# Serial chains between the loops and at the end rebuilt (norms by halves, residual on TensorE, store by halves), third layer's first dot product on ScalarE

## The diff under test

- Norms: epsilon goes into ScalarE's Ln as a bias, and VectorE centres the values meanwhile; a Newton step has three instructions for four; the rectified result is handed to TensorE half by half.
- Second layer: denominators and the add of beta to `X` move into the loop (tiles 13 and 15); the output is added to `X` in the last multiply.
- Third layer, loop: the first product of the dot is taken by ScalarE, between `outer(t)` and `high(t)`.
- Third layer, end: scales go into the weights ahead (GpSimd); sums are copied unscaled, one half by VectorE from the half's own scatter end on, the other by ScalarE; copies and products go piece by piece; TensorE adds `X` into the result's PSUM by identity matmuls before the last scatter, and the norm reads PSUM.
- Fourth layer, start: the first two edge matmul groups start on the source table alone.
- Fourth layer, end: half of the node matmuls moves behind the last scatters; transposes, products, norm and store go by halves.

```diff
 (norms, VectorE)
                 chain(tt(t, y, y, ALU.mult))
-                chain(tt(t, t, v, ALU.mult))
-                chain(ts(t, t, -0.5, 1.5, ALU.mult, ALU.add))
-                chain(tt(y, y, t, ALU.mult))
+                chain(stt(t, t, -0.5, v, ALU.mult, ALU.mult))
+                chain(stt(y, t, 1.5, y, ALU.add, ALU.mult))
...
             def relu_norm(tag):
-                moments(tag, X)
-                for h in range(NH):
-                    last = ts(Hn[:, h], X[:, h], mv[:, h, 0:1], rs[:, 1, h:h + 1], ALU.subtract, ALU.mult)
-                chain(last)
-                ts(Hn[:], Hn[:], 0.0, None, ALU.max).then_inc(sem("h_ready"), 1)
+                moments(tag, lambda h: X[:, h])
+                for h in range(NH):
+                    last = ts(Hn[:, h], X[:, h], mv[:, h, 0:1], 0.0, ALU.subtract, ALU.max)
+                rsqrt(tag, last)
+                for h in range(NH):
+                    ts(Hn[:, h], Hn[:, h], rs[:, 1, h:h + 1], None, ALU.mult).then_inc(sem("h_ready"), 1)
...
 (affine_norm: the same order; beta is in X already)
-                    last = stt(src[:, h], src[:, h], rs[:, 1, h:h + 1], beta, ALU.mult, ALU.add)
-                chain(last)
-                return tt(X[:], X[:], src, ALU.add)
+                    last = stt(X[:, h], src[:, h], rs[:, 1, h:h + 1], X[:, h], ALU.mult, ALU.add)
+                return last
 (third layer, message on VectorE)
-                    ts(m[:, 1], x[:, 1], y[:, 0:1], None, ALU.mult).then_inc(sem("l2_dot"), 1)
+                    dve.wait_ge(sem("l2_first"), t + 1)
...
-                    stt(m[:, 1], x[:, 2], y[:, 1:2], m[:, 1], ALU.mult, ALU.add).then_inc(sem("l2_dot"), 1)
+                    stt(m[:, 1], x[:, 2], y[:, 1:2], l2_first[:, q], ALU.mult, ALU.add).then_inc(sem("l2_dot"), 1)
 (third layer, ScalarE)
+                def first_product(t):
+                    act.wait_ge(sem("l2_g_ps"), t + 1)
+                    act.activation(l2_first[:, t % 2], l2_bank(t)[:, F:2 * F], ACT.Copy,
+                                   scale=Yv[:, bass.ds(t, 1), 0]).then_inc(sem("l2_first"), 1)
...
                         outer(t, j % 2, not (start and j < 2))
+                        if t + 1 < T:
+                            first_product(t + 1)
                         high(t, j % 2, not (start and j < 2))
 (third layer, end, TensorE)
+                pe.wait_ge(sem("l2_msg"), T - 1)
+                pe.wait_ge(sem("f_ev"), T)
+                for h in range(NH):
+                    for k in range(4):
+                        src = X[:, h, 0:F] if k == 0 else X[:, h, F + k - 1:C:3]
+                        pe.matmul(bank(5 + h)[:, k * F:(k + 1) * F], ident[:], src, start=k == 0, stop=False,
+                                  skip_group_check=True)
                 scatter(T - 1, NG - 1, 1, G - 1, False, True)
...
+                for k in range(4):
+                    pe.wait_ge(sem("l2_SV"), k + 1)
+                    for h in range(NH):
+                        m = pe.matmul(bank(5 + h)[:, k * F:(k + 1) * F], SV[:, k, h * P:(h + 1) * P],
+                                      W2sv[:, min(k, 1)], start=False, stop=True, skip_group_check=True)
 (third layer, end, VectorE: the sums, and the residual)
-                dve.wait_ge(sem("l2_scat"), T)
...
-                    for k0, k1, scale in ((0, 1, c * Y0), (1, 2, c / float(np.sqrt(3.0))), (2, 5, c), (5, 8, c * Y0)):
-                        last = ts(l2_agg[:, h, k0:k1], a[:, k0:k1], scale, None, ALU.mult)
...
-                    stt(X[:, h, 0:F], a[:, 0], c, X[:, h, 0:F], ALU.mult, ALU.add)
-                    xv = X[:, h, F:C].rearrange("p (f i) -> p i f", i=3)
-                    last = stt(xv, a[:, 1:4], c, xv, ALU.mult, ALU.add)
+                dve.wait_ge(sem("l2_scat_h0"), 1)
+                for k in range(2):
+                    cp(l2_agg[:, 0, 4 * k:4 * k + 4].rearrange("p a b -> p (a b)"), bank(k)).then_inc(sem("l2_copies"), 1)
...
+                moments("n3", lambda h: bank(5 + h))
 (fourth layer, start, TensorE)
-                node_mm(5, h3T, LW).then_inc(sem("l3_tab_ps"), 1)
-                node_mm(1, h3T, LW, w0=KC).then_inc(sem("l3_tab_ps"), 1)
+                node_mm(1, h3T, LW).then_inc(sem("l3_tab_ps"), 1)
+                pe.wait_ge(sem("x_done"), 3)
+                node_mm(5, h3T, LW, w0=KC).then_inc(sem("l3_tab_ps"), 1)
...
                 pe.wait_ge(sem("l3_ready"), 1)
-                body(0, 0)
+                edge_src(0, 0, 0)
+                edge_src(0, 0, 1)
+                pe.wait_ge(sem("l3_ready"), 2)
+                edge_dst(0, 0, 0)
+                edge_dst(0, 0, 1)
 (fourth layer, end, TensorE)
                             pe.wait_ge(sem("l3b_x"), T - G)
-                            for h in range(NH):
-                                for k in range(KC):
-                                    pe.matmul(bank(4 + h), h3T[:, k, h * P:(h + 1) * P], LW[:, k, :],
-                                              start=k == 0, stop=False)
+                            node_in(0, 0, KC)
...
+                node_in(1, 0, 2)
+                pe.wait_ge(sem("l3_copies"), 1)
+                turn(0, agg3)
+                pe.wait_ge(sem("l3_copies_act"), 1)
+                turn(1, agg3)
+                node_in(1, 2, KC)
...
+                node_agg(0, 0, KC)
+                node_agg(1, 0, 2)
+                turn(0, UA[0])
+                node_agg(1, 2, KC)
+                node_out(0, 0, 2)
+                turn(1, UA[0])
+                node_out(0, 2, KC)
+                node_out(1, 0, KC)
 (the store)
-            sp.wait_ge(sem("x_done"), layers)
-            sp.dma_start(out, X[:]).then_inc(sem("out"), 16)
+            for h in range(NH):
+                sp.wait_ge(sem("x_done"), 4 + h)
+                sp.dma_start(out[:, h], X[:, h]).then_inc(sem("out"), 16)
```

More of the change, by code:

```diff
@@ L479, in onehot_T @@
                 return last
+            c = 1.0 / float(np.sqrt(2 * F))
+            pool.wait_ge(sem("in_l2_weights"), 80)
+            for w, scale in ((W1sv[:, 0, 0], c * Y0), (W1sv[:, 0, 1], c / float(np.sqrt(3.0))), (W1sv[:, 1, 0], c),
+                             (W1sv[:, 1, 1], c * Y0), (W2sv[:], 1.0 / float(np.sqrt(F)))):
+                pool.tensor_scalar(w, w, scale, None, ALU.mult).then_inc(sem("l2_scaled"), 1)
             if layers > 1:
@@ L703, in group @@
                             filter_evict(loop_tile(t - 1))
+                first_product(0)
                 group(0, 0, True, False)
@@ L760, in _ @@
                 act.preload_act_table_set("natural_log_exp_and_others")
-                norm("n3o")
+                for h in range(NH):
+                    norm_half(f"n3o{h}", h)
         @block.tensor
@@ L766, in transpose_nodes @@
             def transpose_nodes(tag, src, k0):
-                pe.wait_ge(sem("h_ready"), NORMS.index(tag) + 1)
-                for k in range(KC):
-                    for h in range(NH):
+                for h in range(NH):
+                    pe.wait_ge(sem("h_ready"), NORMS.index(tag) * NH + h + 1)
+                    for k in range(KC):
                         o = bank(k0 + k // 2)[:, (k % 2) * N + h * P:(k % 2) * N + h * P + P]
                         m = pe.transpose(o, src[:, h, k * P:(k + 1) * P], ident[:])
-                    if k % 2:
-                        m.then_inc(sem("turned_ps"), 1)
+                        if h and k % 2:
+                            m.then_inc(sem("turned_ps"), 1)
             def node_mm(k0, xT, w, nk=KC, w0=0, start=True, stop=True):
@@ L1063, in scatter @@
                                      start, stop)
+                        if stop and h == 0:
+                            m.then_inc(sem("l2_scat_h0"), 1)
                     m.then_inc(sem("l2_scat"), 1)
@@ L1105, in _ @@
                                       start=k == 0, stop=k == 1)
-                m.then_inc(sem("l2_V_ps"), 1)
-                pe.wait_ge(sem("l2_SV"), 1)
-                pe.wait_ge(sem("in_l2_weights"), 80)
-                for h in range(NH):
[L1110 to L1113, removed]
+                    m.then_inc(sem("l2_V_ps"), 1)
@@ L1129, in edge_in, with edge_dst @@
                     s = slice(m * P, (m + 1) * P)
[L1130 to L1134, removed]
-                    pe.matmul(bank(m), WEA[:, 0, s], EA[:, b], start=False, stop=False)
-                    pe.matmul(bank(m), WEA[:, 1, s], EB[:, b], start=False, stop=True).then_inc(sem("l3a_ps"), 1)
+                    for h in range(NH):
+                        for part in range(2):
+                            pe.matmul(bank(m), TAB[:, 0, part, h, s], ST[:, b, h], start=h + part == 0, stop=False)
+                    pe.matmul(bank(m), WEA[:, 0, s], EA[:, b], start=False, stop=False)
+                    pe.matmul(bank(m), WEA[:, 1, s], EB[:, b], start=False, stop=False)
+                def edge_dst(g, b, m):
+                    s = slice(m * P, (m + 1) * P)
+                    for h in range(NH):
```

(139 more changed lines are left out.)

121 lines of the change are left out of this document (69 added, 52 removed).

## The program it belongs to

```python
h = relu(layernorm(x)); x = x + L0(h)   # norm(adj) @ (h @ W.T + b)
h = relu(layernorm(x)); x = x + L1(h)   # attention over edges, + h, layernorm, gamma, beta
h = relu(layernorm(x)); x = x + L2(h)   # below
h = relu(layernorm(x)); x = x + L3(h)   # below

# L2 ("third layer"): per edge, s and v are the 1 + 3 parts of the gathered node
o0b = einsum('efi,ei->ef', vj, Yv) / sqrt(3)         # the dot product: three terms
m   = [sj*Y0, o0b, sj*Yv, vj*Y0] * W(edge)           # 8 x 128 per edge (w, t parts are unused)
agg = segment_sum(m, dst)                            # 256 x 1024
S   = (softplus(agg_s @ W1_s) - log 2) @ W2_s ;  V = (agg_v @ W1_v) @ W2_v ; return [S, V]

# L3 ("fourth layer")
hid = mish(concat(x[src], x[dst], edge_attr) @ W1 + b1)
agg = segment_sum(mish(hid @ W2 + b2), dst)
u   = mish(concat(x, agg) @ W3 + b3)
y   = x + u @ W4 + b4
return (y - mean) * rsqrt(var + 1e-5) * gamma + beta
```

## Baseline

| what | before |
|---|---|
| median of 3 runs | 978.22 us |
| profiled execution: its time / its span | 984.13 us / 982.3 us |
| granted TensorE clock, mean over the span | 0.969 |
| TensorE (PE) busy | 911.7 us (93%) |
| VectorE (DVE) busy | 674.0 us (69%) |
| ScalarE (ACT) busy | 445.9 us (45%) |
| chain that ended last | PE 81%, DVE 15%, ACT 2%, issue 1% |
| second layer's loop | about 165 to 282 us |
| third layer's loop | about 309 to 524 us |
| fourth layer's loop | about 564 to 950 us |

### Its profile

The page is one execution under the profiler, slowest core; times in us unless marked ns, Lnnn a source line. Parts: engine busy times, 40 slices in busy tenths (PEclk is TensorE's granted clock), DMA queues, the critical chain, the costliest instruction groups (busy, mean ns, idle before and its releaser), DMA issues.

```text
span 982.3 us, 13626 instructions
## 1 busy us (share of the span) xinstructions
PE 911.7 (93%) x5052; PEld 716.4 (73%) x5052; DVE 674.0 (69%) x1469; ACT 445.9 (45%) x793; POOL 191.0 (19%) x141
## 2 busy tenths in 40 slices
PE   4898997999977999999995799999999999999995
PEld 3666886888865887778664388888888888888852
DVE  8799975788786999999995555555454444554424
ACT  6435324555544677777662143333333333334311
POOL 1000003444461367766640000000000000000000
PEclk9989998999997999999999799999999999999998
DMA  8113222000002333633330200000000000030000
GB/s 281 44 66 133 94 85 97 17 17 9 10 22 93 117 120 114 212 120 122 93 106 13 73 22 12 11 12 11 11 12 11 11 11 12 12 139 1 1 1 21
DMA packets 27994, 58.11 MB, mean 59 GB/s; under 512 B 4404, under 2 KB 5012, under 8 KB 26776
## 3 DMA queue, kind: packets, MB, share of 16 engines
q1 hardware_dynamic: 27928, 57.24, 17.5%
HBM read 39.91 MB, written 17.32 MB: 58 GB/s over the span
## 4 chain that ended last, share of the span: by engine, by line
PE 81%; DVE 15%; ACT 2%; issue 1%; DMA 0%; DVEq 0%; SPq 0%; ACTq 0%
PE PS L786 15%; PE PS L787 15%; PE PS L1133 12%; PE PS L1150 6%; PE PS L1149 6%; PE PS L1148 6%; DVE MSG L1625 2%; PE PS L943 2%; PE PS L780 2%; PE PS L1136 1%; PE PS L1135 1%; PE PS L950 1%; PE PS L874 1%; PE PS L876 1%; PE PS L877 1%; PE PS L875 1%
## 5 line engine op out<-in xcount | busy, mean ns | idle before, releaser
L786 PE MATMUL PS<-MSG,EN 128*128 128x512 f32 x512 | 205.3, 401 | 8.4 <-DVE MSG L1625 7.4
L787 PE MATMUL PS<-MSG,EN 128*128 128x512 f32 x512 | 200.7, 392 | 0.0
L786 PEld LDWEIGHTS PS<-MSG,EN 128*128 128x128 f32 x512 | 96.6, 189 | 43.0 <-DVE MSG L1625 20.0
L1723 DVE TENSOR_TENSOR HT<-U,HT 128x512 fp32r<-128x512 f32 x64 | 44.3, 692 | 99.3 <-ACT U L744 99.3
L741 ACT ACTIVATE MSG<-U 128x512 fp32r<-128x512 f32 x64 | 40.5, 632 | 157.2 <-DVE U L1728 157.2
L787 PEld LDWEIGHTS PS<-MSG,EN 128*128 128x128 f32 x512 | 96.8, 189 | 19.1 <-issue 0.2
L1723 DVE TENSOR_TENSOR MSG<-U,MSG 128x512 fp32r<-128x512 f32 x64 | 44.3, 692 | 82.5 <-ACT U L744 82.5
L1148 PE MATMUL PS<-W2S,HT 128*128 128x512 f32 x256 | 99.6, 389 | 0.0
L1149 PE MATMUL PS<-W2S,HT 128*128 128x512 f32 x256 | 99.6, 389 | 0.0
L1150 PE MATMUL PS<-W2S,HT 128*128 128x512 f32 x256 | 99.6, 389 | 0.0
L477 POOL TENSOR_SCALAR ST<-src_row,node_col 128x512 fp32r<-128x512 uint8 x32 | 51.8, 1631 | 214.9 <-PE PS L950 150.0
(11 more groups left out here) (305 smaller groups left out, 1820.0 us busy)
## 6 DMA issues: line engine op xcount, KB each, us to landing
WN<-l_filter_w SPq DMA_DIRECT2D x64, 256.0 KB, 2.7
l_filter_w<-WN SPq DMA_DIRECT2D x32, 256.0 KB, 2.0
l_filter_w<-HT SPq DMA_DIRECT2D x32, 256.0 KB, 2.0
L<-in_ea64T SPq DMA_DIRECT2D x32, 128.0 KB, 2.8
EA<-in_ea20T SPq DMA_DIRECT2D x16, 192.0 KB, 2.6
LW<-in_L_W1ab SPq DMA_DIRECT2D x1, 2048.0 KB, 8.0
WN<-in_L_W SPq DMA_DIRECT2D x2, 1024.0 KB, 5.0
LW<-in_L_W SPq DMA_DIRECT2D x1, 2048.0 KB, 9.4
```

The costliest lines, as they stand in the source:

```text
L786: pe.matmul(o, lhsT, hi, start=start, stop=False, skip_group_check=skip)
L787: return pe.matmul(o, lhsT, lo, start=False, stop=stop, skip_group_check=skip)
L1723: tt(lo, l3_scratch(kind, n, j), f(hi), ALU.subtract).then_inc(sem(f"l3{kind}_lo"), 1)
```

## Forecast, written ahead of the run

VectorE and TensorE, nearly level, were taken to bound the third layer's loop, and the serial chain the stretches between loops and the end. Gains of 7, 5, 10, 5 and 4 us sum to 31, 29 kept: 949.0 us, range 941 to 959.

## Timing with the edit

The kernel now needs 2.8% less time.

The changed kernel takes 953.71 us (median of 4 runs, 952.95 to 953.91) where the kernel before takes 980.64 (4 runs, 977.05 to 984.32): ratio 0.9724, 95% interval 0.968 to 0.9767. It is 27 us faster; 949.0 was predicted, within 941 to 959.

What follows compares the result with a forecast made beforehand.

Steps and rivals of the forecast that it cites:

- The loop: Third layer's loop: moving the dot's first product from VectorE to ScalarE, which has room, gains 7 us together.
- The late tiles: Last 20 tiles of the third layer's loop: they lose what TensorE idles, 4 us.
- the tiles with filter work: Early tiles of the third layer's loop: bound by TensorE, so they gain only 3 us.
- The price that could have turned the outcome: Third layer's loop: ScalarE's first product delays the high copy 0.5 us or more in 64 tiles; 32 us lost, 980 us.
- First layers: Up to the third layer: shorter norm chains, and denominators and add onto X off the second layer's output, gain 5 us.
- 1 us each for the two earliest norms: First two norms: without epsilon add, two ScalarE steps and one of four Newton steps, halves handed over earlier, about 1 us each.
- Second loop to third: Third layer's end to fourth layer's loop: unscaled pipelined copies, residual in PSUM, shorter norm, hidden second table parts gain 10 us.
- the residual in PSUM takes four adds onto X away: Third layer's end: residual in PSUM saves four adds onto X, within the 10 us for that stretch; no size of its own.
- The end: Fourth layer's end: node matmuls moved behind the last scatters give 5 us, norm and store by halves 4 us.
- TensorE's part: Fourth layer's end: half the 6.87 us of node matmuls fills waits behind the last scatters, 5 us, if messages come 3.4 us earlier.
- the norm and store: Fourth layer's end: by halves they leave about 3.6 of 7.3 us of chain, without the 1.23 us add: 4 us.
- 31 less 2: Whole kernel: gains sum to 31 us, of which 29 are kept, since new waits appear where chains are cut.

## Afterwards

### Why the prediction was right, and which step missed

The main cause of the measured outcome is what the prediction named: serial chains between the loops and at the end that were shortened, and one VectorE operation less in each of the third layer's 64 tiles. With the first product alone put back on VectorE the changed kernel took 961.2 us, where the changed kernel itself, measured beside it, took 952.1 and the kernel before 979.3. So that move is worth 9.1 us in it, 7.9 of them seen in the loop, and all the rest of the change is worth the other 18 of the 27 us. The split depends on what is undone: with the first product alone moved in the kernel before, that kernel gained 4.6 us by the medians (974.3 beside 978.9).

**The loop: forecast 7 us, 9.2 in the traces, 7.9 by undoing it.** The late tiles went from 3.23 to 2.96 us as forecast, and the last 20 from 65.4 to 61.6 us, 3.9 for 4. The step that failed is that the tiles with filter work were bound by TensorE and so would give only 3 us; it rested on 588 matmuls that need 133 of 140 us, beside 132.75 us of VectorE. They were bound by VectorE: with the product back on it the tiles took 3.23, 3.23, 3.23, 3.42 us there too, TensorE issued 561 matmuls in 130 us against 573 without, and the first 47 of the 63 steps from tile to tile took 4.7 us longer. Now TensorE sets 3.17 us there (14 matmuls a tile at 0.227). The other 1.3 us of the 9.2 are luck: in the traced execution of the kernel before, TensorE had a granted clock of 0.54 in the loop's first 7.5 us, and one step took 4.63 us, which takes 3.27 with the product put back. The price that could have turned the outcome, the product on ScalarE holding up the high part in each tile by 0.5 us or more, didn't come: in the whole loop VectorE waited for a high part once, 0.4 us. It did wait for ScalarE's product, 4.7 us in 42 tiles, but in a stretch where TensorE sets the pace.

**First layers: forecast 5 us, 3.6 in the traces.** From the second layer's last low part to the third layer's first, where the second layer's output and the third layer's norm stand, the time went from 30.8 to 26.9 us, 3.9 less; some of it is clock, as the granted clock was 0.83 there and is 0.94. The step that failed is 1 us each for the two earliest norms: up to the second layer's first low part only 0.3 us was gained, and that stretch varies by 1.7 us between traces of one kernel. Moving the denominators and beta into the second layer's loop cost it 0.6 us (115.8 to 116.4 us), which was put at nothing.

**Second loop to third: forecast 10 us, 7.4 in the traces.** The failed step is "the residual in PSUM takes four adds onto X away", counted as a plain gain. The identity matmuls are 16 instructions, 2.67 us, and stand ahead of the last scatter, which they hold up by 2.4 us although its input is ready. With the residual back on VectorE the kernel took 950.4 us and not 952.1. The four adds that the move saves cost 1.65 us, and a norm that reads PSUM centres in 1.82 us where X in SBUF takes 0.87. By the Trainium skill, "VectorE: DVE Perf Modes", section "Why PSUM operands drop a tier", an operand in PSUM keeps a float32 operation from the mode that reads one tensor by both ports. The two rows agree with that, as far as four strided pieces against two whole ones can be compared. With these 1.6 us given back the stretch would still be 1 us short of the 10; no run tells which term that is.

**The end: forecast 9 us, 10.4 in the traces; the split was off.** TensorE's part, from the node products to the last product, went from 30.8 to 24.2 us, 6.6 for the forecast 5; the norm and store gave the rest, 3.8 for 4. But half of the node products moved behind the scatters, named as the source of the 5, is worth 2: with that half back in its place the kernel took 954.3 us and not 952.1. The other 4 to 5 us go with the order by halves, in which one half's products run while the other half is copied, goes through Mish and is transposed, so that TensorE waits for neither: before, it was idle for 4.0 of 22.2 us behind the last scatters, and now for nothing. No run undid that order alone, so this part rests on the two traces. Some of it is clock. In the kernel before 16 matmuls of one product took 8.84 us after such waits, 0.55 us each, at a granted clock of 0.92 over the stretch; in the changed kernel 12 took 5.15, 0.43 each, at 1.00. Of the two levels, 1.2 and 2.4 GHz, TensorE before fell to the lower one for a part of the end; 22.2 us at 0.92 is 1.8 us by estimate. The Trainium skill, "TensorE: Matmul & The Clock Gate", section "What's actually happening", says that the clock is held down by default and activity lifts it. The two stretches agree; that waits of 0.8 and 0.4 us left the clock at 1.00, with the node products put back, shows that not every wait costs it.

**The sum.** 7 + 5 + 10 + 9 = 31 less 2 gave 949.0; the traces give 9.2 + 3.6 + 7.4 + 10.4 = 30.6. That the two sums agree this well is luck: the loop and the end came out 2.2 and 1.4 us above, the first layers and the third layer's end 1.4 and 2.6 below, and some 3 us of the 30.6 (1.3 in the loop, 1.8 at the end by estimate) are TensorE's clock, which the forecast has no term for. The 3 to 5 us between the measured 952.1 and 953.7 us and the forecast are of another kind. 978.2 was the base of the forecast, while the 30.6 us are between spans of 982.3 and 951.7, and the traced execution of the kernel before is 3 to 6 us longer than its medians. The forecast's base and its rows were of different executions. The same shows with the first product alone moved in the kernel before: 4.6 us by the medians, where the loop is 9.5 us shorter in the traces. Which stretch of the kernel before is shorter in its common executions was not caught in a trace and stays open.

### What to carry to other kernels

- Where two engines are both near 100% busy, don't decide by busy time which one bounds: count the instructions of each in the stretch and multiply by the issue pitch seen where that engine runs alone. Leave out of the stretch any part with a lower granted clock. Here 588 matmuls at 0.226 us were 133 of 140 us; about half of the missing 7 us was the lower clock at the loop's start, the rest gaps that VectorE made (575 matmuls in 133.3 us at full clock), and these went with VectorE's operation (573 in 130).
- Work put on an "idle" engine is in order behind and ahead of something. Look at what stands right behind it: 2.67 us of identity matmuls ahead of the last scatter cost more than the 1.65 us of adds that they replaced.
- Split a serial tail into two independent halves and alternate them. It hides copies and activations behind the other half's matmuls.
- Before taking times for a forecast from a trace, set the traced execution's own time beside the median: if it is longer, gains read from it are too large for the median.

### What the runs showed of the hardware

- The kernel before has executions of two kinds on one chip, 977 to 980.5 us at a mean granted clock of 0.974 to 0.979 and about 983 to 984 at 0.969 to 0.973; both traces of it, taken at different times, are alike to 0.1 us. The changed kernel, with shorter waits, takes 951.6 to 953.9 us in 8 runs at 0.979 to 0.983.
- A transfer to PSUM by float32 identity matmul of a 128 x 128 block is two instructions, 16 for 8 blocks, in 2.67 us. In the trace's records the instructions of the blocks that read X contiguously start 0.11 us apart, those of the blocks that read every third column 0.17. A bare VectorE add of four such blocks into SBUF takes 0.8 us.
- Waits of 0.8 and 0.4 us on TensorE left its granted clock at 1.00 in the stretch; in the kernel before, with idle time of 4 us in 22, it was 0.92.
- At the lower of the two clock levels the first of the 32 float32 128x512 instructions ahead of the fourth layer's loop start 0.85 us apart, and at the higher the later ones 0.43 (the changed kernel).
